# Projecting four units of two batches before the other two batches are turned

### What does this kernel compute?

```
h = layernorm(x)                       # 4 x 256 x 256
zxbcdt = h @ W_in.T                    # z 512, xBC 768, dt 64
xBC = silu(causal_conv(xBC, w))        # 4 taps per channel, along the tokens
dt = softplus(dt_raw + dt_bias)
a = dt * A;  cum = cumsum(a)           # along the tokens, 64 heads
y = state-space sum over all earlier tokens, from xs, B, C, dt, cum
out = x + rmsnorm(y * silu(z)) * norm_w @ W_out.T
```

### Which lines change?

- The identity matrix (64 KB) is no load of its own any more but the first 128 columns of the vectors' load, which moves ahead of the tokens of batch 1.
- The weights of channel tiles 1 and 2 (256 KB) are a load of their own, ahead of the tokens of batches 2 and 3; tile 3 is loaded alone, later.
- Batch 1 is normalised on VectorE like the others, no longer on ScalarE with a shift. Its statistics come before batch 0 is normalised.
- TensorE turns batches 0 and 1 one after the other, projects units 0 and 1, then units 2 and 3 of the same batches, and only then turns batches 2 and 3. Units 4 and 5 take the places that 2 and 3 had.
- VectorE takes the six taps of batch 0 ahead of the statistics of batches 2 and 3, and the taps of units 2 and 3 ahead of those of the own tokens.
- The numbers of keep_warm matmuls at the front change.

```diff
@@ -50,7 +50,7 @@
 FIRST = 2
 
 
-WARM_FRONT, WARM_LOAD = (6, 0), (3, 4, 3)
+WARM_FRONT, WARM_LOAD = (0, 4), (2, 2, 3)
 WARM_START, WARM_GATE, WARM_NORM, WARM_TURN, WARM_SCALE, WARM_ROUTE, WARM_HEADS = 10, (2, 1), 2, 2, 9, 2, (2, 2)
 
 
...
@@ -115,20 +115,21 @@
...
-        vecs = sb("vecs_sb", MX * TAPS + 2 + MZ + H)
+        vecs = sb("vecs_sb", P + MX * TAPS + 2 + MZ + H)
...
-        at = MX * TAPS
+        at = P + MX * TAPS
+        ident, conv_w = vecs[:, 0:P], vecs[:, P:at].rearrange("p (m k) -> p m k", k=TAPS)
...
@@ -177,11 +178,11 @@
 
         in_x = [sem(f"in_x{b}") for b in range(B)]
         ones_set, hT_own_ready = sem("ones_set"), sem("hT_own_ready")
-        in_ident, in_dt, in_wb, in_w0, in_wx, in_vecs, in_decay, in_z, in_cbm, in_own, in_out, in_experts, in_route, in_heads, in_last = sems(
-            "in_ident in_dt in_wb in_w0 in_wx in_vecs in_decay in_z in_cbm in_own in_out in_experts in_route in_heads in_last")
-        pool_const, stats, var_log1, rstd_ready, shift_ready, hT_ps, hT_sb = sems(
-            "pool_const stats var_log1 rstd_ready shift_ready hT_ps hT_sb")
-        h_ready, h_ready_act = sems("h_ready h_ready_act")
+        in_dt, in_wb, in_w0, in_w1, in_wx, in_vecs, in_decay, in_z, in_cbm, in_own, in_out, in_experts, in_route, in_heads, in_last = sems(
+            "in_dt in_wb in_w0 in_w1 in_wx in_vecs in_decay in_z in_cbm in_own in_out in_experts in_route in_heads in_last")
+        pool_const, stats, var_log1, rstd_ready, hT_ps, hT_sb = sems(
+            "pool_const stats var_log1 rstd_ready hT_ps hT_sb")
+        h_ready = sem("h_ready")
         dt_ps, u_ready, sp_act, dt_ready, dta_ready, scanned, w_exp, w_heads_ready, w_past_ps, dt_own_ps, dt_own_sb, ex_ps, \
             ex_sb, w_past_ready = sems(
             "dt_ps u_ready sp_act dt_ready dta_ready scanned w_exp w_heads_ready w_past_ps dt_own_ps dt_own_sb ex_ps ex_sb "
@@ -279,15 +280,15 @@
                 return tile[tuple(slice(None) for _ in form.split())].rearrange(f"p {form[2:]} -> p ({form[2:]})")
 
             load(flat(x_all[:, 0, :, :], "p c d"), t["x_past"][0], in_x[0])
-            load(ident[:, :], t["ident"], in_ident)
+            load(vecs[:, :], t["vecs"], in_vecs)
             load(flat(x_all[:, 1, :, :], "p c d"), t["x_past"][1], in_x[1])
-            load(vecs[:, :], t["vecs"], in_vecs)
             load(flat(w_x[:, MB, :, :], "p k n"), t["w_b"], in_wb)
             load(flat(w_x[:, 0, :, :], "p k n"), t["w_0"], in_w0)
+            load(flat(w_x[:, 1:3, :, :], "p m k n"), t["w_1"], in_w1)
             for b in range(2, B):
                 load(flat(x_all[:, b, :, :], "p c d"), t["x_past"][b], in_x[b])
             load(flat(w_dt[:, :, :], "p k n"), t["w_dt"], in_dt)
-            load(flat(w_x[:, 1:MB, :, :], "p m k n"), t["w_1"], in_wx)
+            load(flat(w_x[:, 3, :, :], "p k n"), t["w_3"], in_wx)
             load(flat(w_x[:, MC, :, :], "p k n"), t["w_c"], in_wx)
             load(flat(decay_m[:, :, :], "p s j"), t["decay_masks"], in_decay)
             load(flat(router[:, :, :], "p k r"), t["router_w"], in_route)
@@ -313,10 +314,7 @@
         def _(pe):
             def transpose_h(b):
 
-                if b == 1:
-                    pe.wait_ge(h_ready_act, 1)
-                else:
-                    pe.wait_ge(h_ready, max(b, 1))
+                pe.wait_ge(h_ready, b + 1)
                 if b >= 2:
                     pe.wait_ge(hT_sb, b - 1)
                 for c in range(C):
@@ -414,31 +412,33 @@
                     mm = pe.matmul(first_psum(n, b), w_x[:, m, kd, :], hT[:, kd, b, 0:PAST], start=(kd == 0), stop=(kd == KD - 1))
                 mm.then_inc(first_ps, 1)
 
-            pe.wait_ge(in_ident, 16)
+            pe.wait_ge(in_vecs, 16)
             transpose_h(0)
+            transpose_h(1)
             keep_warm(WARM_LOAD[0], FIRST_WARM_BANK)
             pe.wait_ge(hT_sb, 1)
             pe.wait_ge(in_wb, 16)
             first_channels(0, 0)
             pe.wait_ge(in_w0, 16)
             first_channels(1, 0)
-            keep_warm(WARM_LOAD[1], FIRST_WARM_BANK)
-            transpose_h(1)
             pe.wait_ge(hT_sb, 2)
             first_channels(0, 1)
             first_channels(1, 1)
+            pe.wait_ge(in_w1, 16)
+            past_channels(2)
+            past_channels(3)
             transpose_h(2)
+            keep_warm(WARM_LOAD[1], FIRST_WARM_BANK)
             transpose_h(3)
             keep_warm(WARM_LOAD[2], FIRST_WARM_BANK)
             step_sizes()
             pe.wait_ge(in_wx, 32)
             own_channels(0)
             own_channels(1)
-            past_channels(2)
+            past_channels(4)
             own_step_sizes()
-            past_channels(3)
+            past_channels(5)
             exponents()
-            past_channels(4)
 
 
             pe.wait_ge(in_z, 16)
@@ -448,7 +448,6 @@
                 mm = pe.matmul(PS[:, 5, :], hT_own[:, kd, :], w_z[:, kd, :], start=(kd == 0), stop=(kd == KD - 1))
             mm.then_inc(z_ps, 1)
             past_weights()
-            past_channels(5)
 
             def past_products(pair):
 
@@ -670,24 +669,21 @@
 
             act.wait_ge(pool_const, 2)
             deviation(0)
+            deviation(1)
             turned(0)
-            deviation(1)
+            turned(1)
             act.wait_ge(in_vecs, 16)
             first_tap_of_first(0, 0)
-            act.wait_ge(shift_ready, 1)
-            for c in range(C):
-                ins = act.activation(x_all[:, 1, c, :], x_all[:, 1, c, :], ACT.Identity, scale=rs[:, 1, c:c + 1],
-                                     bias=shift[:, c:c + 1])
-            ins.then_inc(h_ready_act, 1)
-            deviation(2)
             first_tap_of_first(1, 0)
-            turned(1)
-            deviation(3)
-            turned(2)
             act.wait_ge(first_ps, 2 * FIRST)
             first_tap_of_first(0, 1)
             first_tap_of_first(1, 1)
+            deviation(2)
+            first_tap(2)
+            deviation(3)
+            turned(2)
             turned(3)
+            first_tap(3)
 
             def own_first_tap(group):
                 act.wait_ge(own_ps, group + 1)
@@ -708,6 +704,7 @@
             act.activation(u_log[:, :, :], u_log[:, :, :], ACT.Ln, bias=1.0).then_inc(sp_act, 1)
             own_first_tap(0)
             own_first_tap(1)
+            first_tap(4)
 
             def unit_silu(n):
                 m, pair = UNITS[n]
@@ -718,11 +715,10 @@
             act.wait_ge(dt_own_ps, 1)
             act.activation(dt_own[:, :, :], PS[:, 3, 0:2 * H].rearrange("p (s h) -> p s h", s=2), ACT.Copy)\
                .then_inc(dt_own_sb, 1)
-            first_tap(2)
             act.wait_ge(pool_const, 5)
             act.wait_ge(scanned, 2)
             act.activation(w_heads[:, :, 0:PAST], dta_from[:, :, 1:], ACT.Exp).then_inc(w_exp, 1)
-            first_tap(3)
+            first_tap(5)
             half = B * H
             act.wait_ge(ex_ps, 1)
             act.activation(ex_slot[:, :, :], PS[:, 1, 0:NS * H].rearrange("p (i h) -> p i h", h=H), ACT.Exp)\
@@ -734,7 +730,6 @@
             act.wait_ge(w_past_ps, 1)
             act.activation(w_past[:, :, :, :, :].rearrange("p a c b h -> p (c b) a h"),
                            PS[:, 0, :].rearrange("p (i a h) -> p i a h", a=2, h=H), ACT.Copy).then_inc(w_past_ready, 1)
-            first_tap(4)
             for group in range(2):
                 act.wait_ge(own_taps, 3 * HALO * (group + 1))
                 mine = xc_own[:, 3 * group:3 * group + 3, :]
@@ -751,7 +746,6 @@
             unit_silu(1)
             act.wait_ge(z_ps, 1)
             act.activation(z[:, :], PS[:, 5, :], ACT.Silu).then_inc(z_sb, 1)
-            first_tap(5)
             act.wait_ge(xs_own_ps, 1)
             act.activation(xs_own[:, :], PS[:, 4, :], ACT.Copy).then_inc(xs_own_sb, 1)
             act.wait_ge(cb_own_ps, 1)
@@ -988,20 +982,34 @@
                                             ALU.subtract, ALU.mult)
                 ins.then_inc(h_ready, 1)
 
-            def shifted(b):
-
-                dve.wait_ge(rstd_ready, b + 1)
-                dve.scalar_tensor_tensor(shift[:, :], mv[:, b, :, 0], -1.0, rs[:, b, :], ALU.mult, ALU.mult)\
-                   .then_inc(shift_ready, 1)
+            def tap_of_first(n, b, tap):
+
+                m, _ = UNITS[n]
+                mine = xc[:, m, b, tap:]
+                before, after = (past_taps if b else first_taps)[tap - 1:tap + 1]
+                dve.wait_ge(before, n + 1)
+                dve.scalar_tensor_tensor(mine, first_psum(n, b)[:, 0:PAST - tap], conv_w[:, m, HALO - tap:TAPS - tap], mine,
+                                         ALU.mult, ALU.add).then_inc(after, 1)
 
             token_stats(0)
+            token_stats(1)
             normalised(0)
-            token_stats(1)
+            normalised(1)
+            dve.wait_ge(in_vecs, 16)
+            tap_of_first(0, 0, 1)
+            tap_of_first(0, 0, 2)
+            tap_of_first(1, 0, 1)
```

(53 more changed lines are left out.)

### Where does the old version spend its time?

One profiled execution on the slowest core, in us unless ns is written; L12 is line 12 of the kernel. 1 busy time (PEld: TensorE's weight loads), 2 busy tenths in 40 slices (PEclk: granted clock), 3 DMA queues, 4 the chain that ended last, 5 costly groups with the idle time before them and its releaser, 6 DMA issues.

```text
span 84.6 us, 1480 instructions; the slowest of 8 cores (84.0 to 84.6 us)
## 1 busy us (share of the span) xinstructions
PE 76.2 (90%) x532; PEld 56.7 (67%) x532; DVE 51.6 (61%) x134; ACT 42.1 (50%) x114; POOL 30.7 (36%) x52
## 2 busy tenths in 40 slices
PE   5999958789999996999999999999999999989950
PEld 5999938629646452657547354577998989867820
DVE  0344466990399986599999995733648160365430
ACT  6023393719930699995337986072121032566600
POOL 2000001110660287599999999702300030040000
PEclk9999999999999999999999999999999999999999
DMA  2879979997997763000000000000000000000001
GB/s 21 208 148 294 272 197 332 243 173 197 306 240 178 162 171 111 0 0 0 0 0 0 0 0 8 0 0 0 0 0 0 0 0 12 0 0 0 0 0 62
DMA packets 4423, 7.06 MB, mean 83 GB/s; under 512 B 704, under 2 KB 2752, under 8 KB 4288
## 3 DMA queue, kind: packets, MB, share of 16 engines
q1 hardware_dynamic: 4416, 6.97, 32.0%
HBM read 6.83 MB, written 0.13 MB: 82 GB/s over the span
## 4 chain that ended last, share of the span: by engine, by line
PE 52%; ACT 17%; DVE 14%; DMA 7%; issue 4%; SPq 3%; DVEq 0%; ACTq 0%
PE PS L478 7%; DMA x_all<-in_x_past 7%; DVE xc_own L1014 5%; PE PS L387 5%; PE PS L362 4%; PE PS L569 4%; PE PS L575 4%; PE PS L494 4%; SPq L276 3%; PE PS L627 2%; PE PS L334 2%; PE PS L549 2%; PE PS L503 2%; PE PS L414 2%; ACT xc L650 2%
## 5 line engine op out<-in xcount | busy, mean ns | idle before, releaser
L1023 DVE SCALAR_TENSOR_TENSOR xc<-PS,vecs_sb,xc 128x446 f32<-128x446 f32 (+2 forms) x24 | 15.1, 671 | 2.2 <-ACT xc L650 2.1
L362 PE MATMUL PS<-ones 128*128 128x128 f32 x92 | 14.6, 313 | 1.1 <-DVE ones L973 1.1
L362 PEld LDWEIGHTS PS<-ones 128*128 128x128 f32 x92 | 13.8, 226 | 1.4 <-DVE ones L973 1.1
L387 PE MATMUL PS<-hT,w_x 128*128 128x448 f32 x32 | 13.6, 548 | 0.0
L387 PEld LDWEIGHTS PS<-hT,w_x 128*128 128x128 f32 x32 | 5.5, 190 | 3.6 <-issue 3.5
L716 ACT ACTIVATE xc<-xc 128x448 f32<-128x448 f32 x10 | 5.6, 585 | 4.4 <-DVE xc L1023 4.4
L1014 DVE SCALAR_TENSOR_TENSOR xc_own<-PS,vecs_sb,xc_own 128x128 f32<-128x128 f32 x18 | 4.7, 344 | 3.6 <-ACT xc_own L695 3.6
L875 POOL COPY hT_own<-hT 128x64 f32<-128x64 f32 x4 | 0.9, 236 | 15.4 <-ACT hT L662 15.4
L928 POOL TENSOR_TENSOR src<-xsd,ex_slot 128x512 f32<-128x512 f32 x6 | 6.2, 1070 | 0.0
L979 DVE BATCH_NORM_STATS2 st<-x_all 128x6 f32<-128x256 f32 x8 | 3.0, 417 | 5.2 <-DMA x_all<-in_x_past 5.2
L494 PEld LDWEIGHTS PS<-ident_sb,xc 128*128 128x128 f32 (+1 forms) x32 | 3.5, 135 | 3.3 <-DVE past_src L1077 1.3
(11 more groups left out here) (182 smaller groups left out, 144.1 us busy)
## 6 DMA issues: line engine op xcount, KB each, us to landing
x_all<-in_x_past SPq DMA_DIRECT2D x4, 256.0 KB, 5.3
experts_w<-in_ctxT SPq DMA_DIRECT2D x1, 1024.0 KB, 15.1
w_z<-in_w_z SPq DMA_DIRECT2D x1, 512.0 KB, 8.8
w_out_sb<-in_w_out SPq DMA_DIRECT2D x1, 512.0 KB, 11.9
cb_m<-in_cb_masks SPq DMA_DIRECT2D x1, 448.0 KB, 7.8
w_x<-in_w SPq DMA_DIRECT2D x1, 384.0 KB, 5.7
w_qk<-in_w_qk SPq DMA_DIRECT2D x1, 256.0 KB, 11.9
w_v<-in_w_v SPq DMA_DIRECT2D x1, 256.0 KB, 13.4
```

Of the source, the lines that this page charges most:

```text
L362: pe.matmul(PS[:, bank, 0:P], ones[:, :], ones[:, :], start=True, stop=True)
L387: mm = pe.matmul(unit_psum(n), w_x[:, m, kd, :], hT[:, kd, 2 * pair:2 * pair + 2, 0:PAST], start=(kd == 0), stop=(kd == KD - 1))
L1023: dve.scalar_tensor_tensor(mine[:, :, tap:], unit_psum(n)[:, :, 0:PAST - tap], conv_w[:, m, HALO - tap:TAPS - tap], mine[:, :, tap:], ALU. ...
```

### What were the times without the change?

| | |
|---|---|
| time, median of 3 | 86.55 us (86.21 to 86.56) |
| profiled execution | 86.45 us, span of its slowest core 84.6 us |
| busy share TensorE / VectorE / ScalarE / GpSimd | 90% / 61% / 50% / 36% |
| chain that ended last | TensorE 52%, ScalarE 17%, VectorE 14%, DMA 7% |
| tap of a unit on VectorE (L1023) | 24, 671 ns each |
| matmul of a unit (L387) | 32, 548 ns each, overlapped |
| granted TensorE clock | 0.999 on this core |

### What happened to the run time?

The kernel now needs 3.9% more time.

The kernel became slower: 90.28 us (89.95 to 90.51) against 86.42 us for the kernel before beside it, a ratio of 1.039 with a 95% interval of 1.030 to 1.049. The forecast was 86.2 us, between 85.4 and 87.0.

A forecast was written before the change was run, and what follows sets the result against it. Bound by a serial front to 17 us, a ScalarE and VectorE chain, then TensorE from 37.91 us. Front +0.85, ScalarE -1.05 and fewer TensorE waits start unit 7 near 37.6: -0.3 us, 86.2 us, range 85.4 to 87.0.

The forecast's parts named there:

- TensorE waits less for weighted tokens: Near the own tokens: VectorE has two units' taps less there, so TensorE no longer waits for weighted tokens.
- The start of unit 7: On TensorE, which then runs almost without a gap until 54 us: starts near 37.6 instead of 37.91 us.
- The front: Up to the step sizes: batches 2 and 3 are turned by 18.1 us, so step sizes start 0.85 us later than 17.23.
- What ScalarE gives back: ScalarE's chain behind the scans: one first tap of 0.53 us is left of three, so 1.05 us goes.
- The rival path to slower: VectorE holds step sizes or own taps back 1.6 us, not 0.85: about 87.0 us; slower by over 0.5% had chance 0.23.
- The loads: x loads of batches 2 and 3: arrive later behind 256 KB of weights, but before VectorE asks for them.

### Why was the prediction wrong?

**The main cause.** Units 2 and 3 were moved to the front of TensorE's order, and all later units moved up with them. This left TensorE idle for 2.04 us (0.5 to 0.8 before) while it waits for silu of the own tokens, near 32 to 36 us. In that idle stretch or up to 1.8 us behind it the granted clock fell from 2.4 to 1.2 GHz on six of eight cores, and the next unit took 2.00 to 3.19 us there instead of 1.67. Filling the stretch with eight matmuls on ones brought the kernel from a ratio of 1.039 to 1.020; filling an idle stretch in the front as well (TensorE had lost the six matmuls on ones that ran between the landings of the first two batches) brought it to 1.016. With the order put back, so that unit 5 fills the later stretch again, and the six matmuls on ones in front, the ratio was 0.988; with the same six and the new order it was 1.029, so the order alone is worth 4.1 per cent. The 3.9 per cent are thus made up of some 2.3 for the clock (1.039 against 1.016), and 2.8 for the order where the clock is whole (1.016 against 0.988), less 1.2 that the kept parts gain. The 2.8 go with the later start of the step sizes: 17.8 to 19.1 us with both stretches filled, 14.2 to 15.8 with the order put back. The later fall and this later start are the work of the new order. The slow clock in the front isn't: it goes with the six matmuls on ones that were taken away there.

**The step that failed.** The forecast counted only how late each piece starts, with each matmul at its length in the trace before, at full clock. It wrote that ScalarE's chain gets shorter and TensorE waits less for weighted tokens, and drew the work of TensorE out of the stretch ahead of the own tokens without asking what TensorE would do there instead. The start of unit 7, on which its sum rests, was to come 0.3 us earlier; it came at 37.88 us on a core at full clock and at 41.06 on the slowest, against 37.74 on the slowest core before. It also treated the changed numbers of matmuls on ones as of no account. Nothing in its range of 85.4 to 87.0 us had room for a lower clock.

**The front: right in kind, too small for the slowest core.** Forecast was a start of the step sizes at 18.1 us, 0.85 later than 17.23. At full clock, with batch 1 landing at 6.29 us, it was 18.37. But the comparison was between one core's 17.23, the latest of eight (16.5 to 17.2), and a sum with one landing. Before, batch 1 was normalised on ScalarE from a shift that VectorE computed only behind the statistics of batch 2, so on seven of eight cores the step sizes started 7.7 us behind batch 2's landing, and batch 1 had time to spare. VectorE on core 2 before, waiting for batch 2:

```profile
9.54 0.75 DVE L979 BATCH_NORM_STATS2 st<-x_all 128x6 f32<-128x256 f32 x2 [2.29 <-DMA x_all<-in_x_past]
```

In the changed kernel they start 12.08 us behind batch 1's statistics, on each core that keeps its rate, so each delay of that landing (7.30 us on the slowest core, 4.63 on the fastest) goes through to the end. On the slowest core the step sizes started at 20.47 us: 1 us by the landing, 1.1 by a slow clock in the front.

**What ScalarE gives back: right.** Forecast was 1.05 us from two first taps fewer behind the scans, by the copy of the own tokens. On a core at full clock ScalarE started that copy 16.91 us behind the step sizes instead of 17.94. The two stretches of TensorE from the step sizes to the first past products shrank from 16.2 to 15.65 us and from 5.84 to 5.37 us, 1.0 us together. The same core then lost 0.47 us of it ahead of TensorE's last use of the past tokens (13.73 us behind the first past products instead of 13.26), where TensorE now waits 0.54 us for a silu.

**The rival path to slower: half of it was there, and it wasn't the main cause.** It feared that VectorE, by its taps or by its statistics placed behind taps, would hold back the own taps or the step sizes by 1.6 us. The own taps weren't held: they started 5.22 to 5.23 us behind the step sizes on all cores, before as after, with 0.9 us of VectorE's time to spare. The statistics behind the taps ended together with TensorE's units: on a core at full clock VectorE had batch 2 normalised at 16.00 us and TensorE began to turn it at 16.05, straight behind unit 3. Which of the two would have held the step sizes alone is open.

**The loads: right.** Batches 2 and 3 land behind 256 KB more of weights, but VectorE asks for batch 2 only at 11.9 us and later, with no wait for the transfer. With the order put back, and the same loads, the kernel took 85.03 us against 86.07 before.

The Trainium skill, page "TensorE: Matmul & The Clock Gate", section "What's actually happening", says that "the default state is throttled, and activity releases the throttle", with 1.2 and 2.4 GHz as the two rates. By that rule the trace agrees: in stretches that lie wholly on one side the granted clock was 1.00 or 0.50, each fall told of above came in or up to 1.8 us behind an idle stretch of 2.0 us, and with the later one filled no core fell there. The page "Perfetto Trace Analysis" of the Trainium skill asks in its section "Matmul Optimizations" that matmuls "execute back-to-back in batches"; the run with eight useless matmuls more, and a ratio of 1.020 instead of 1.039, is a case of it.

### What carries over to other kernels?

When work of TensorE is moved earlier, look at what stays where it was: an idle stretch that grew from 0.8 to 2.04 us could cost more (up to 2.6 us on a core) than the move could have won (1 us), since the matmuls behind it ran at half the clock. In a program of eight cores, ask which transfer the chain starts from, and take its landing on all cores, as the latest one sets the time. A change of several parts is worth taking apart: here the loads, the normalising, the joint turning of two batches and the other numbers of matmuls on ones were worth 1.2 per cent together, hidden behind an order that cost 4.1.

### What did the runs show of the hardware that was not expected?

- The recorded clock can be 1.00 while matmuls run at half rate, ahead of the first change on record. On core 0 of the changed kernel the record says 1.00 up to 12 us, yet each 128x128 matmul that turns batches 0 and 1 took 421 ns, against 273 on core 4; the lengths, not the record, showed it (core 0, then core 4). The first matmuls on ones, from 1 to 5 us, took 421 ns or more on core 4 as well, under a record of 1.00:

```profile
L322 PE MATMUL PS<-vecs_sb,x_all x8: 421/421/421, 8.1 to 9.6; 128*128 128x128 f32 x8
```

```profile
L322 PE MATMUL PS<-vecs_sb,x_all x8: 273/273/328, 8.0 to 9.0; 128*128 128x128 f32 x8
```

- The same idle stretch of 2.04 us, met at nearly the same time, was followed by a fall on core 5 and not on core 4 (33.97 and 34.02 us). How long the low clock lasted also differed: the unit behind took 3.19 us on cores 0 and 5, but part of it ran at full rate on core 1.
- The tokens of batch 1, issued at the same place in the queue on each core, had landed by 4.63 us on one core and landed at 7.30 us on another, within one execution.
